# Relative attention on one core: all bias and score products of a slot first, then the values, then both turns

## The chip, the cores and the metric

The program runs on one core of one Trainium2 chip. The metric is the device time of one execution, in microseconds, as the median of three runs. The program is a chain of twelve stages (four attentions and the mixture-of-experts layers around them); the change is in one of them, the relative attention, and the other stages stand as they were.

## The reference, cut to what matters

The input is `x` of shape (8, 512, 128): 8 batches of 512 tokens. The stage has 16 heads of 8 channels.

```
qkv = (x @ Wqkv.T + bqkv).reshape(b, s, h, 3 * hd)
q, k, v = jnp.split(qkv, 3, axis=-1)
content = einsum('bhik,bhjk->bhij', q, k) / scale
offsets = clip(idx[None, :] - idx[:, None], -w, w) + w        # w = 128
rp = einsum('bhik,rk->bhir', q, Wr) + br                      # r = 257 offsets
pos = take_along_axis(rp, offsets)
attn = softmax(content + pos, axis=-1)
out = einsum('bhij,bhjk->bhik', attn, v)
```

## The kernel before, in words

The stage is `relative_attention` (all lines are those of the kernel before). A slot `n` is one batch, four heads and one tile of 128 queries; there are 8 x 16 = 128 slots. The four heads of a slot are two pairs: pair 0 uses rows 0 to 63 of SBUF and of TensorE's array (32 for a head), pair 1 rows 64 to 127. A slot has five kinds of TensorE work:

- `biases_of` (L3340, products L3350, L3354, L3358): the relative biases of one pair, three rounds of two products, up to 383 columns. They are made `AHEAD` = 6 slots early. ScalarE copies pair 0 (L3483) and VectorE pair 1 (L3605) into SBUF, SyncE stores the rows to DRAM (`store_biases`, L3195) and loads them back skewed, so that each query's row is shifted to its place (`load_biases`, L3204, into `pos`).
- `scores` (L3370, L3374, and L3379 to L3387 for the keys beyond the window): query times key of one pair, two or five rounds, made `LEAD` = 3 slots early. VectorE adds `pos`, writes the sum to `t` and takes the row's highest value (`highest`, L3596).
- `turned` (L3397): eight transposes of `t` by the identity, then the max products (L3403), two of 512 columns, which subtract the row's highest value from the turned scores. ScalarE takes the exponential of a turned pair into `pT` (`probabilities`, L3489).
- `values` (L3420): 32 products of the slot before (`BEHIND` = 1), probabilities times values.
- `misc`, the side products: in odd slots the highest values are turned into rows (L3439), in seven of eight even slots a projection of the next batch (L3431, L3434) or the turned output of the last one (L3445).

The first three kinds write to PSUM through a ring of three buffers `psR` of two banks each. `ring` numbers the blocks in the order in which TensorE makes them, and `room` makes a block wait until the block three places ahead of it has been read: a score block by `max_done` (VectorE), a turned block by `exp_done` (ScalarE), a bias block by `rel_taken_a` or `rel_taken_v`.

The order of the work is written out by hand, one loop over `n` for each engine. On TensorE a slot goes: biases, scores and turn of pair 0, the odd slots' side product, the values, then biases, scores and turn of pair 1, and the even slots' side product. With six blocks a slot and three buffers, biases always stand in buffer 0, scores in 1, turned scores in 2. All engines take their instructions in order, so whatever stands behind a waiting one waits too.

Of the kernel before, what the change touches and what calls it, by code (L numbers as in the profile page):

```python
# [13 lines left out]
NB, T, D = 8, 512, 128  # L14
# [2978 lines left out]
def relative_attention(nc, name, W, xnt, X, PR, SPREAD):  # L2993
# [4 lines left out]
    AHEAD, LEAD, BEHIND = 6, 3, 1  # L2998
# [10 lines left out]
    def live(n):  # L3009
        return 0 <= n < NS  # L3010

    def task(n):

        if n % 2:
            pair = (n + 1) // 2
            return ("m", pair) if 0 <= pair < NS // 2 else None
        kind, b = EVEN.get(n % SLOTS), n // SLOTS
        if kind == "t":
            return (kind, (b - 1) * TILES + (n % SLOTS - 6) // 2) if 0 <= b - 1 < NB else None
        return (kind, b + 1) if kind and 0 <= b + 1 < NB else None  # L3020
# [8 lines left out]

    ring, misc_used = {}, {}  # L3030
    for n in range(FIRST, LAST):
        for pair in range(2):
            for kind, u in (("R", n + AHEAD), ("S", n + LEAD), ("T", n)):
                if live(u):
                    ring[kind, u, pair] = len(ring)
        if task(n):
            misc_used[task(n)] = len(misc_used)
    ring_order = list(ring)

    with Stage(nc, name) as st:  # L3040
# [95 lines left out]
        with nc.Block() as block:  # L3136
# [184 lines left out]
            def _(pe):  # L3321
# [125 lines left out]
                    ins.then_inc(misc_ready, 1)  # L3447

                for n in range(FIRST, LAST):
                    if live(n + AHEAD):  # L3450
                        biases_of(n + AHEAD, 0)
                    if live(n + LEAD):
                        scores(n + LEAD, 0)
                    if live(n):
                        turned(n, 0)
                    if n % 2 and task(n):
                        misc(n)
                    if live(n - BEHIND):
                        values(n - BEHIND)
                    if live(n + AHEAD):  # L3460
                        biases_of(n + AHEAD, 1)
                    if live(n + LEAD):
                        scores(n + LEAD, 1)
                    if live(n):
                        turned(n, 1)
                    if n % 2 == 0 and task(n):
                        misc(n)

            @block.scalar
            def _(a_):  # L3470
                a_.wait_ge(const_in, 16 * NCN)
                for j in range(2):
                    a_.activation(bkf[:, j:j + 1], bk[:], ACT.Identity, bias=far[:, j:j + 1], scale=HD ** -0.5
                                  ).then_inc(bias_ready, 1)
                a_.wait_ge(bias_ready, 2)

                def take_biases(n):

                    c = biases(n % 4)
                    a_.wait_ge(rel_ready, 2 * n + 1)  # L3480
                    if n >= 2:
                        a_.wait_ge(rel_stored[(n - 2) % 4], 16 * ((n - 2) // 4 + 1))
                    a_.copy(rp[:, n % 2, 0:2, 0:c], psR[ring["R", n, 0] % RING][:, :, 0:c]).then_inc(rel_taken_a, 1)  # L3483

                def probabilities(n, pair):
                    a_.wait_ge(turned_ready, 2 * n + pair + 1)
                    if n >= PTB:
                        a_.wait_ge(values_done, n - PTB + 1)
                    a_.activation(pT[:, n % PTB, 2 * pair:2 * pair + 2], psR[ring["T", n, pair] % RING][:], ACT.Exp  # L3489
                                  ).then_inc(exp_done, 1)  # L3490

                def gather(n):

                    b, m, it = spot(n)
                    a_.wait_ge(values_done, n + 1)
                    if b >= 2:
                        a_.wait_ge(out_done, TILES * (b - 1))
                    a_.copy(oU[:, b % 2, m], psO[:]).then_inc(heads_out, 1)

                def rows(n):  # L3500
                    pair = task(n)[1]
                    a_.wait_ge(misc_ready, misc_used["m", pair] + 1)
                    if pair >= 2:
                        a_.wait_ge(turned_ready, 4 * (pair - 1))
                    a_.copy(mrow[:, pair % 2].rearrange("p k i -> p (k i)"), psX[:, 0:256]).then_inc(rows_ready, 1)
                    a_.wait_ge(rows_ready, pair + 1)
                    a_.sem_inc(misc_free, 1)

                def misc(n):
                    kind, b = task(n)  # L3510
                    if kind == "q":
                        a_.wait_ge(misc_ready, misc_used[kind, b] + 1)
                        if b >= 1:
                            a_.wait_ge(parts_done, 3 * b - 2)
                        a_.activation(whole[:, 0], psX[:], ACT.Identity, bias=bq[:, 0:1]).then_inc(whole_done, 1)
                        a_.wait_ge(whole_done, 3 * b + 1)
                        a_.sem_inc(misc_free, 1)
                    elif kind == "k":
                        a_.wait_ge(misc_ready, misc_used[kind, b] + 1)
                        if b >= 1:  # L3520
                            a_.wait_ge(parts_done, 3 * b)
                        a_.activation(whole[:, 1], psX[:], ACT.Identity, bias=bkf[:, 0:1], scale=HD ** -0.5
                                      ).then_inc(whole_done, 1)
                        a_.activation(whole[:, 2, 0:T // 2], psX[:, T // 2:T], ACT.Identity, bias=bkf[:, 1:2],
                                      scale=HD ** -0.5).then_inc(whole_done, 1)
                        a_.wait_ge(whole_done, 3 * b + 3)
                        a_.sem_inc(misc_free, 1)

                for n in range(FIRST, LAST):
                    if live(n + AHEAD):  # L3530
                        take_biases(n + AHEAD)
                    if live(n):
                        probabilities(n, 0)
                    if n % 2 and task(n):
                        rows(n)
                    if live(n - BEHIND) and (n - BEHIND) % 4 == 3:
                        gather(n - BEHIND)
                    if live(n):
                        probabilities(n, 1)
                    if n % 2 == 0 and task(n):  # L3540
                        misc(n)

            @block.vector
            def _(v):
# [87 lines left out]
                        v.tensor_tensor(xo[:, it], o[:, it % 2], xt[:, it], ALU.add).then_inc(out_done, 1)  # L3632

                for n in range(FIRST, LAST):
                    if live(n + LEAD):
                        highest(n + LEAD, 0)
                    if live(n + AHEAD):
                        take_biases(n + AHEAD)
                    if live(n + LEAD):
                        highest(n + LEAD, 1)  # L3640
                    if n % 2 == 0 and task(n):
                        misc(n)
# [1343 lines left out]
```

## Time and profile before

| | |
|---|---|
| median of 3 runs | 5035.83 us |
| lowest, highest | 5035.33, 5109.89 us |
| span of the profiled execution | 5141.8 us |
| mean granted TensorE clock of it | 0.779 |
| TensorE products busy | 3630.8 us, 71% of the span |
| VectorE, ScalarE, GpSimd busy | 49%, 33%, 34% |

The profiled execution is one execution of its own; its span runs from its first to its last instruction, and the profile tells no time around it. It lies 106 us over the median of the timed runs. TensorE's end times are modelled, so its starts are what is read. A granted clock of 1.00 is 2.4 GHz and one of 0.50 is 1.2 GHz.

### The profile page before, as it was taken

What the parts mean: (1) busy time and instruction counts of PE and PEld (TensorE: products, weight loads), DVE (VectorE), ACT (ScalarE), POOL (GpSimd) and SP (SyncE); (2) the same over time, 40 slices, a digit from 0 to 9 for tenths busy, and PEclk for the clock granted to TensorE, in tenths of its full rate; (3) what the DMA queues carried; (4) which work ended last, traced back from release to release, by engine and by line L of the source; (5) the groups of instructions that cost most, each with busy time, mean ns of one, the idle gap of its engine ahead of it and who ended that gap; (6) DMA issues with size and microseconds to landing.
All of it is one profiled execution on the core that took longest, in us unless ns stands there. A gap on an engine that the chain in (4) does not pass through costs nothing. (4 is left out here: it accounts for less than half of the span.)

```text
span 5141.8 us, 78397 instructions
## 1 busy us (share of the span) xinstructions
PE 3630.8 (71%) x26871; PEld 2271.8 (44%) x26910; DVE 2498.4 (49%) x6284; ACT 1689.8 (33%) x3293; POOL 1745.0 (34%) x2260
## 2 busy tenths in 40 slices
PE   7917999999887586389898486354535572888655
PEld 4904556666567364234343265252235350222234
DVE  4524335555543375544544365633343813777671
ACT  1703334444335121244444121232104110655411
POOL 4852112222158253433332144452026151211114
PEclk9956559988988697589999698667657655999855
DMA  4537558887644204122321302332033342111124
GB/s 146 81 78 213 162 166 244 254 241 223 193 123 51 69 11 132 43 67 53 75 54 39 84 9 90 97 88 65 0 105 63 93 96 81 56 62 60 61 81 96
DMA packets 476660, 515.10 MB, mean 100 GB/s; under 512 B 46166, under 2 KB 434076, under 8 KB 473948
## 3 DMA queue, kind: packets, MB, share of 16 engines
q1 hardware_dynamic: 397724, 432.65, 28.6%
q0 software_dynamic: 75104, 71.31, 7.7%
q10 hardware_dynamic: 3456, 6.29, 0.3%
q8 instruction: 217, 3.56, 0.3%
q14 instruction: 159, 1.30, 0.1%
HBM read 304.19 MB, written 236.21 MB: 105 GB/s over the span
## 5 line engine op out<-in xcount | busy, mean ns | idle before, releaser
L3489 ACT ACTIVATE a_pT<-a_psR 128x1024 f32<-128x1024 f32 x256 | 262.3, 1024 | 525.6 <-PE a_psR L3403 525.6
L3596 DVE CUSTOM_DVE_ANT_0 a_t<-a_psR,a_pos 128x512 f32<-128x512 f32 x512 | 332.3, 687 | 211.0 <-PE a_psR L3374 79.3
L1704 DVE TENSOR_REDUCE a_mx<-a_psR 128x2 f32<-128x1024 f32 x256 | 301.0, 1219 | 99.9 <-PE a_psR L1543 88.4
L3397 PE MATMUL a_psR<-a_ident,a_t 128*128 128x128 f32 x2048 | 339.2, 319 | 7.2 <-ACT a_pT L3489 6.0
L1635 ACT ACTIVATE a_pT<-a_psR 128x1024 f32<-128x1024 f32 x256 | 261.1, 1025 | 220.8 <-PE a_psR L1561 217.5
L3397 PEld LDWEIGHTS a_psR<-a_ident,a_t 128*128 128x128 f32 x2048 | 267.4, 162 | 102.0 <-issue 59.4
L3289 POOL CAST a_mz<-a_mx 128x8 bf16<-128x8 f32 x64 | 13.9, 218 | 755.1 <-DVE a_mx L3596 686.0
L4373 POOL DMA_INDIRECT X<-m_ys,m_xi x156 | 244.8, 1570 | 56.0 <-issue 44.6
L3605 DVE COPY a_rp<-a_psR 128x766 f32<-128x766 f32 (+1 forms) x128 | 113.7, 889 | 285.9 <-PE a_psR L3358 277.3
L1230 DVE TENSOR_REDUCE a_mx<-a_psR 128x1 f32<-128x512 f32 (+1 forms) x256 | 147.4, 618 | 169.2 <-PE a_psR L1012 168.6
L938 POOL TENSOR_SCALAR_AFFINE_SELECT a_pT<-a_pT 128x256 f32<-128x256 f32 (+1 forms) x192 | 104.4, 544 | 336.4 <-ACT a_pT L1117 330.6
L1117 ACT ACTIVATE a_pT<-a_psR 128x384 f32<-128x384 f32 (+1 forms) x384 | 181.1, 524 | 113.4 <-PE a_psR L1032 97.8
L2012 PE MATMUL a_psS<-a_prB,a_ident 128*128 128x256 f32 x512 | 142.0, 441 | 62.1 <-DVE a_prB L2171 62.1
L1055 PE MATMUL a_psO<-a_pT,a_va 128*64 128x512 f32 (+3 forms) x1024 | 185.4, 463 | 0.5 <-ACT a_oU L1124 0.5
L4455 PE MATMUL m_psG<-m_bT,m_wg 128*128 128x128 f32 x1248 | 171.6, 281 | 1.4 <-ACT m_bT L4505 0.7
L3420 PE MATMUL a_psO<-a_pT,a_va 128*32 128x128 f32 x4096 | 164.9, 311 | 1.1 <-ACT a_pT L3489 1.1
L1557 PE MATMUL a_psR<-a_qA,a_kA 32*128 32x512 bf16 x512 | 98.7, 390 | 86.6 <-ACT a_pT L1635 86.5
L4365 POOL DMA_INDIRECT XS<-m_rows,m_sloti x128 | 123.7, 966 | 102.9 <-DVE m_gt L4592 64.5
L4455 PEld LDWEIGHTS m_psG<-m_bT,m_wg 128*128 128x128 f32 x1248 | 155.2, 195 | 5.0 <-issue 3.4
L320 PE MATMUL p_psY<-p_ident,p_y 128*128 128x128 f32 x96 | 26.8, 434 | 183.9 <-DVEq L259 183.9
L2012 PEld LDWEIGHTS a_psS<-a_prB,a_ident 128*128 128x128 f32 x512 | 113.2, 226 | 87.3 <-issue 38.0
L4007 ACT COPY m_wg<-m_wall 128x392 f32 (+1 forms) x156 | 88.7, 568 | 163.2 <-DVE m_ys L4185 66.6
(560 smaller groups left out, 9299.3 us busy)
## 6 DMA issues: line engine op xcount, KB each, us to landing
PR<-a_rp SPq DMA_DIRECT2D x96, 766.0 KB, 5.5
a_pos<-PR SPq DMA_DIRECT2D x64, 768.0 KB, 6.7
a_pos<-PR SPq DMA_DIRECT2D x64, 512.0 KB, 6.2
a_spreadi<-INV SPq DMA_DIRECT2D x32, 512.0 KB, 8.0
PR<-a_rp SPq DMA_DIRECT2D x32, 510.0 KB, 5.1
XS<-in_XS_fill_dram SPq DMA_DIRECT2D x6, 2574.0 KB, 13.4
m_xs<-XS SPq DMA_DIRECT2D x24, 528.0 KB, 5.5
r_wgu<-in_L_wgu_dram SPq DMA_DIRECT2D x64, 192.0 KB, 2.4
```

Source lines behind the costliest of these rows:

```text
L1055: ins = pe.matmul(psO[64 * e:64 * e + 64, 128 * j:T], va[:, s, j, h:h + DV], pT[:, buf, e, at[j]:at[j] + L], start=(j == 0), stop=(j == 3))
L1117: a_.activation(pT[:, n % PTB, e, 0:L], psR[x % RING][:, 0:L], ACT.Exp).then_inc(exp_done, 1)
L1230: ins = v.tensor_reduce(mx[:, P % 2, it, e:e + 1], psR[x % RING][:, 0:L], AX.X, ALU.max, negate=True)
L1635: a_.activation(pT[:, n % PTB, 2 * pair:2 * pair + 2], psR[x % RING][:], ACT.Exp).then_inc(exp_done, 1)
L1704: v.tensor_reduce(mx[:, u // 4 % 2, u % 4, 2 * pair:2 * pair + 2], psR[x % RING][:], AX.X, ALU.max, negate=True).then_inc(max_done, 1)
L2012: ins = pe.matmul(psS[u % 2][:, j * 256:(j + 1) * 256], ident[:], prB[:, u % 2, 2 * j:2 * j + 2, :, d * HEADS:(d + 1) * HEADS], start=(d = ...
L3397: pe.matmul(ps[:, e, j * 128:(j + 1) * 128], t[:, n % 4, 2 * pair + e, j * 128:(j + 1) * 128], ident[:], start=(j == 0), stop=False, is_tr ...
L3420: ins = pe.matmul(psO[32 * g:32 * g + 32, it * 128:(it + 1) * 128], va[:, b % 2, j, 16 * h:16 * h + 32], pT[:, n % PTB, g, j * 128:(j + 1) ...
L3489: a_.activation(pT[:, n % PTB, 2 * pair:2 * pair + 2], psR[ring["T", n, pair] % RING][:], ACT.Exp).then_inc(exp_done, 1)
L3596: v.tensor_tensor_reduce(out=t[:, n % 4, g], in0=psR[ring["S", n, pair] % RING][:, e], in1=pos[:, it, g], scale=1.0, scalar=-3e38, op0=ALU ...
L4373: pool.indirect_dma_start(out=full, out_offset=bass.IndirectOffsetOnAxis(ap=xi[:, j:j + 1], axis=0), in_=ys[:, j], in_offset=None, compute ...
L4455: ins = pe.matmul(psH[j % 2][:, c * 128:(c + 1) * 128], wg[:, j % 4, c * 128:(c + 1) * 128], bT[:, j % 2], start=True, stop=True)
```

## The change

TensorE's slot becomes: biases of both pairs, scores of both pairs, the side product (odd or even), the values of the slot before, then turn and max products of pair 0 and of pair 1. The numbering of the ring follows, so each of its three buffers now holds all kinds in turn. On ScalarE both exponentials stand at the end of a slot, behind the side work and the copy of the heads; on VectorE the bias copy stands ahead of both pairs' max instead of between them. SyncE, GpSimd and all sizes are as before.

```diff
     for n in range(FIRST, LAST):
-        for pair in range(2):
-            for kind, u in (("R", n + AHEAD), ("S", n + LEAD), ("T", n)):
+        for kind, u in (("R", n + AHEAD), ("S", n + LEAD), ("T", n)):
+            for pair in range(2):
                 if live(u):
                     ring[kind, u, pair] = len(ring)
...
                 for n in range(FIRST, LAST):          # TensorE
-                    if live(n + AHEAD):
-                        biases_of(n + AHEAD, 0)
-                    if live(n + LEAD):
-                        scores(n + LEAD, 0)
-                    if live(n):
-                        turned(n, 0)
-                    if n % 2 and task(n):
+                    for pair in range(2):
+                        if live(n + AHEAD):
+                            biases_of(n + AHEAD, pair)
+                    for pair in range(2):
+                        if live(n + LEAD):
+                            scores(n + LEAD, pair)
+                    if task(n):
                         misc(n)
                     if live(n - BEHIND):
                         values(n - BEHIND)
-                    if live(n + AHEAD):
-                        biases_of(n + AHEAD, 1)
-                    if live(n + LEAD):
-                        scores(n + LEAD, 1)
-                    if live(n):
-                        turned(n, 1)
-                    if n % 2 == 0 and task(n):
-                        misc(n)
+                    for pair in range(2):
+                        if live(n):
+                            turned(n, pair)
...
                 for n in range(FIRST, LAST):          # ScalarE
                     if live(n + AHEAD):
                         take_biases(n + AHEAD)
-                    if live(n):
-                        probabilities(n, 0)
                     if n % 2 and task(n):
                         rows(n)
+                    if n % 2 == 0 and task(n):
+                        misc(n)
                     if live(n - BEHIND) and (n - BEHIND) % 4 == 3:
                         gather(n - BEHIND)
                     if live(n):
+                        probabilities(n, 0)
                         probabilities(n, 1)
-                    if n % 2 == 0 and task(n):
-                        misc(n)
...
                 for n in range(FIRST, LAST):          # VectorE
-                    if live(n + LEAD):
-                        highest(n + LEAD, 0)
                     if live(n + AHEAD):
                         take_biases(n + AHEAD)
                     if live(n + LEAD):
+                        highest(n + LEAD, 0)
                         highest(n + LEAD, 1)
```

How a slot in the middle of the stage stands on TensorE before (psR0 to psR2 are the three buffers of the ring; an `x` behind a row counts equal instructions):

```order
L3370 MATMUL a0_4_psR1<-a0_4_lA,a0_4_qA 128x512 x2
L3374 MATMUL a0_4_psR1<-a0_4_lB,a0_4_qA 128x512 x2
L3397 MATMUL a0_4_psR2<-a0_4_ident,a0_4_t 128x128 x8
L3403 MATMUL a0_4_psR2<-a0_4_mrow,a0_4_minus 128x512 x2
L3439 MATMUL a0_4_psX<-a0_4_ident16,a0_4_mz 128x128 x2
L3420 MATMUL a0_4_psO<-a0_4_pT,a0_4_va 32x128 x16
L3350 MATMUL a0_4_psR0<-a0_4_wA,a0_4_qA 128x383 x2
L3354 MATMUL a0_4_psR0<-a0_4_wB,a0_4_qA 128x383 x2
L3358 MATMUL a0_4_psR0<-a0_4_wC,a0_4_plus 128x383 x2
L3370 MATMUL a0_4_psR1<-a0_4_lA,a0_4_qA 128x512 x2
L3374 MATMUL a0_4_psR1<-a0_4_lB,a0_4_qA 128x512 x2
L3397 MATMUL a0_4_psR2<-a0_4_ident,a0_4_t 128x128 x8
```

And the same slot on TensorE now, from its start:

```order
L3350 MATMUL a0_4_psR0<-a0_4_wA,a0_4_qA 128x383 x2
L3354 MATMUL a0_4_psR0<-a0_4_wB,a0_4_qA 128x383 x2
L3358 MATMUL a0_4_psR0<-a0_4_wC,a0_4_plus 128x383 x2
L3350 MATMUL a0_4_psR1<-a0_4_wA,a0_4_qA 128x383 x2
L3354 MATMUL a0_4_psR1<-a0_4_wB,a0_4_qA 128x383 x2
L3358 MATMUL a0_4_psR1<-a0_4_wC,a0_4_plus 128x383 x2
L3370 MATMUL a0_4_psR2<-a0_4_lA,a0_4_qA 128x512 x2
L3374 MATMUL a0_4_psR2<-a0_4_lB,a0_4_qA 128x512 x2
L3370 MATMUL a0_4_psR0<-a0_4_lA,a0_4_qA 128x512 x2
L3374 MATMUL a0_4_psR0<-a0_4_lB,a0_4_qA 128x512 x2
L3439 MATMUL a0_4_psX<-a0_4_ident16,a0_4_mz 128x128 x2
L3420 MATMUL a0_4_psO<-a0_4_pT,a0_4_va 32x128 x16
```

The second bias block has moved from behind the values to behind the first, into buffer 1; the score blocks stand in buffers 2 and 0, and the turns, which follow the values, in 1 and 2.

What the score blocks wait for on TensorE before (in brackets the semaphores of a wait):

```order
L3403 MATMUL a0_4_psR2<-a0_4_mrow,a0_4_minus 128x512 x2
L3350 MATMUL a0_4_psR0<-a0_4_wA,a0_4_qA 128x383 [waits a0_4_rel_taken_v]
L3350 MATMUL a0_4_psR0<-a0_4_wA,a0_4_qA 128x383
L3354 MATMUL a0_4_psR0<-a0_4_wB,a0_4_qA 128x383 x2
L3358 MATMUL a0_4_psR0<-a0_4_wC,a0_4_plus 128x383 x2
L3370 MATMUL a0_4_psR1<-a0_4_lA,a0_4_qA 128x384 [waits a0_4_max_done]
L3370 MATMUL a0_4_psR1<-a0_4_lA,a0_4_qA 128x384
```

And now, in the two score blocks of a slot on TensorE:

```order
L3358 MATMUL a0_4_psR1<-a0_4_wC,a0_4_plus 128x255 x2
L3370 MATMUL a0_4_psR2<-a0_4_lA,a0_4_qA 128x256 [waits a0_4_exp_done]
L3370 MATMUL a0_4_psR2<-a0_4_lA,a0_4_qA 128x256
L3374 MATMUL a0_4_psR2<-a0_4_lB,a0_4_qA 128x256 x2
L3379 MATMUL a0_4_psR2<-a0_4_rA,a0_4_qA 128x256 x2
L3383 MATMUL a0_4_psR2<-a0_4_rB,a0_4_qA 128x256 x2
L3387 MATMUL a0_4_psR2<-a0_4_wC,a0_4_plus 128x256 x2
L3370 MATMUL a0_4_psR0<-a0_4_lA,a0_4_qA 128x256 [waits a0_4_rel_taken_a]
```

The scores' wait for VectorE's max (`max_done`) has become one for ScalarE's exponential (`exp_done`) in the first block and one for ScalarE's bias copy (`rel_taken_a`) in the second.

## Rows read from the trace of the kernel before

**Rows 1.** Windows, whole stage: us; PE, PEld, DVE, ACT, POOL busy; PEclk; DMA share; GB/s.

```profile
428.00:1384.00 956.00, 927.05 (x10130) 581.74 (x10126) 454.48 (x1230) 390.23 (x492) 194.90 (x448) 0.81 0.73 212
```

**Rows 2.** Windows, ScalarE's L3489 alone: us, busy time (count), PEclk, DMA share, GB/s.

```profile
501.00:623.00 122.00, 23.55 (x23) 0.50 0.52 153
654.00:763.00 109.00, 20.48 (x20) 0.50 0.54 159
824.00:912.00 88.00, 27.66 (x27) 1.00 0.83 240
924.00:1018.00 94.00, 29.79 (x30) 1.00 0.86 252
1029.00:1124.00 95.00, 29.78 (x30) 1.00 0.86 251
```

**Rows 3.** Timeline, TensorE, one slot at clock 1.00: start, us, engine, line, count, [idle].

```profile
1060.71 0.34 PE L3350 MATMUL a_psR<-a_wA,a_qA 32*128 32x383 bf16 x2
...
1061.21 0.38 PE L3370 MATMUL a_psR<-a_lA,a_qA 32*128 32x512 bf16 x2
...
1061.74 1.09 PE L3397 MATMUL a_psR<-a_ident,a_t 128*128 128x128 f32 x8
1062.77 0.39 PE L3403 MATMUL a_psR<-a_mrow,a_minus 3*128 3x512 bf16 x2
1062.77 0.33 PE L3350 MATMUL a_psR<-a_wA,a_qA 32*128 32x383 bf16 x2
...
1063.64 0.39 PE L3370 MATMUL a_psR<-a_lA,a_qA 32*128 32x512 bf16 x2 [0.21 <-DVE a_mx L3596]
...
1064.27 1.09 PE L3397 MATMUL a_psR<-a_ident,a_t 128*128 128x128 f32 x8
...
1065.62 1.08 PE L3420 MATMUL a_psO<-a_pT,a_va 128*32 128x128 f32 x32
1066.63 0.34 PE L3350 MATMUL a_psR<-a_wA,a_qA 32*128 32x383 bf16 x2
```

**Rows 4.** Timeline, ScalarE and VectorE, in the same slot.

```profile
1063.20 1.02 ACT L3489 ACTIVATE a_pT<-a_psR 128x1024 f32<-128x1024 f32 x1 [2.32 <-PE a_psR L3403]
...
1064.12 0.79 ACT L3483 COPY a_rp<-a_psR 128x766 f32<-128x766 f32 x1
...
1064.43 0.69 DVE L3596 CUSTOM_DVE_ANT_0 a_t<-a_psR,a_pos 128x512 f32<-128x512 f32 x1 [0.84 <-PE a_psR L3374]
```

**Rows 5.** Timeline, TensorE, one slot at clock 0.50.

```profile
540.70 0.39 PE L3350 MATMUL a_psR<-a_wA,a_qA 32*128 32x255 bf16 x2
...
546.45 1.97 PE L3397 MATMUL a_psR<-a_ident,a_t 128*128 128x128 f32 x8
548.36 0.61 PE L3403 MATMUL a_psR<-a_mrow,a_minus 3*128 3x512 bf16 x2
548.89 1.94 PE L3420 MATMUL a_psO<-a_pT,a_va 128*32 128x128 f32 x32
550.76 0.50 PE L3350 MATMUL a_psR<-a_wA,a_qA 32*128 32x383 bf16 x2
```

**Rows 6.** Timeline, max products and exponential at clock 0.50.

```profile
806.22 0.61 PE L3403 MATMUL a_psR<-a_mrow,a_minus 3*128 3x512 bf16 x2
...
806.87 1.02 ACT L3489 ACTIVATE a_pT<-a_psR 128x1024 f32<-128x1024 f32 x1 [4.80 <-PE a_psR L3403]
```

**Rows 7.** Timeline, TensorE, where the clock fell from 1.00 to 0.50.

```profile
803.49 0.28 PE L3370 MATMUL a_psR<-a_lA,a_qA 32*128 32x256 bf16 x2 [1.63 <-DVE a_mx L3596]
...
915.43 0.28 PE L3370 MATMUL a_psR<-a_lA,a_qA 32*128 32x256 bf16 x2 [2.01 <-DVE a_mx L3596]
```

**Rows 8.** Timeline, TensorE, where the clock rose from 0.50 to 1.00.

```profile
759.20 1.97 PE L3397 MATMUL a_psR<-a_ident,a_t 128*128 128x128 f32 x8
...
761.97 1.53 PE L3420 MATMUL a_psO<-a_pT,a_va 128*32 128x128 f32 x32
763.43 0.34 PE L3350 MATMUL a_psR<-a_wA,a_qA 32*128 32x383 bf16 x2
```

## The prediction

> **What bounds the kernel now.** I read four views in this order: the windows of the stage, the probabilities counted in windows, the timeline of one slot at each clock level, and the timeline where the clock fell and rose. Everything that the change touches lies in one stage, the relative attention (the window from 428 to 1384 us of the span holds all its probabilities).
>
> In the stage TensorE (PE) is the bound: 927 of 956 us busy, VectorE next with 454, granted clock 0.81 on average [rows 1]. The reader is to see that "busy" hides two things. First, the clock: it knows two levels here, 1.00 (2.4 GHz) and 0.50 (1.2 GHz). Two probabilities (L3489) make a slot, so two low stretches give (122 + 109) us over 21.5 slots, 10.74 us a slot, and three high ones (88 + 94 + 95) us over 43.5, 6.37 us [rows 2]. A mean of 0.81 means 38% of 956 us, some 363 us, at the low level: 34 of 128 slots. The check: 128 x 6.37 + 34 x (10.74 - 6.37) = 815 + 149 = 964 us, against 956 measured. So the low clock alone costs some 149 us, and the number of low slots is the first thing to forecast.
>
> Second, a slot is not all work. A high slot without side product runs from 1060.71 to 1066.63, 5.92 us [rows 3]. In it the second scores start at 1063.64, though their bias products needed only 0.50 us from 1062.77: 0.37 us of waiting for a max, since each kind of product has one buffer of its own and hands it from pair to pair. 6.37 - 5.92 leaves 0.45 us a slot for side products (and mixed tile sizes).
>
> **What the change removes.** Row 1062.77 stands twice: the max products of one pair and the bias products of the other start together [rows 3]. They use different quarters of the array's rows, and a pair's products (two quarters) run beside the other pair's. Products of the same pair follow each other, at 0.17 us a round of 383 columns (0.50 us for three rounds) and 0.21 us for 512 (1061.21 to 1061.74 holds two rounds and a step of 0.10 to the turn). In the new order bias, bias, score, score the last round of each block runs beside the first of the next, three times: the four blocks take 0.50 + 0.50 + 0.43 + 0.43 = 1.86 us less 0.17 + 0.17 + 0.21, so 1.31 us, and one step of 0.10 falls away. The overlap of max and bias products stays. No instruction is added or dropped on any engine; DMAs keep their places on SP and POOL.
>
> **What it adds.** Six blocks now go through three buffers in another turn, so each buffer serves all kinds. The first scores take the buffer of the previous slot's second turn and wait for its exponential; the second scores take the buffer of the first biases and wait for ScalarE's copy of them. Both waits hang on one engine in a row. Count from the max products that end a slot (t = 0, where the next biases start too): ScalarE begins the exponential 0.43 later (1062.77 to 1063.20), takes 1.02, and PE starts 0.05 behind it (1064.27) [rows 3, 4]. So the first scores start at 1.50, though the order would let them start at 0.68. ScalarE's bias copy, queued behind that exponential, takes 0.79 [rows 4] and ends at 2.24: the second scores start at 2.29 instead of 1.93. Behind the waiting scores stand on PE the rest of the slot: side product, values, both turns. Nothing hides it.
>
> The new high slot: 2.29 + 0.43 (second scores) + 0.10 (step) + 1.01 (values, 1065.62 to 1066.63) + 1.35 (turn and max products, 1064.27 to 1065.62) + 1.03 (second turn, 1061.74 to 1062.77) = 6.21 us, against 5.92 [rows 3]. Other waits are not late: VectorE's max of a pair begins 0.79 after the pair's first score product (1063.64 to 1064.43 [rows 3, 4]) and takes twice 0.69, so the two pairs are through at 3.7 and 5.1, while their buffers are asked for at 5.2 and 6.2. ScalarE's side work, moved ahead of the exponentials, lies between 2.24 and the first of them at about 5.3 and costs nothing. VectorE's bias copy now stands ahead of both maxima and waits, as before, for the store of the rows two slots older: where that DMA is late, both maxima are late with it. In a steady slot it is not; at a batch change I bound it by a pause like those of [rows 7], 2 us, 16 us in eight batches, inside the range and not in the sum. With the 0.45 of side products, which come after the scores and cover none of the wait: 6.66 us, 128 x 6.66 = 852 us if the clock never fell (before: 815).
>
> The new low slot: products take twice as long, ScalarE does not. Exponential 0.65 after the max products (806.22 to 806.87) [rows 6], plus 1.02 + 0.05: first scores at 1.72, where the order would let them start at 1.28; second scores at 1.67 + 0.79 + 0.05 = 2.51. Then 0.85 + 0.15 (second scores and step, twice the high values, rounded down) + 1.87 + (1.91 + 0.53) + 1.91 = 9.73 us, with turn, max and values products from 546.45 to 550.76; before, such a slot took 10.06 [rows 5]. It gains 0.33, so 10.74 becomes about 10.4. A low slot then costs 3.75 us over a high one, and the stage takes 852 + 3.75 x (low slots).
>
> **How many low slots.** This is not shown by the trace for the new order, so I bound it: none, 852 us, or all 128, 1332 us. The rows: the clock fell where PE stood still next to bias and score products, 1.63 us before 803.49 and 2.01 us before 915.43, where VectorE's max came late [rows 7]; the high stretches of [rows 2] are about a batch long each, so it is one fall a batch. The new high slot stands still there in every slot, 0.82 and then 0.36 us, 1.2 us within the first 2.3. That is less in one piece than at any fall read, more than the 0.37 that the clock now survives: more falls, not surely one a slot. The Trainium skill ("TensorE: Matmul & The Clock Gate", "A second HAM failure mode: psum-queue depth-cycling") says that cycling through PSUM buffers each iteration makes PE pause so often that its clock swings between the two levels; by that rule the falls come and the sum is the one below. The trace agrees in kind (both falls are waits for a buffer), not in length; by the length of the falls read alone the sum would be rival 1's.
>
> The clock rose where PE had run without bias and score products: turns from 759.20, max and side products, values, and at 763.43 products run at the high rate [rows 8]. Values and both turns now stand in one run of 1.87 + 4.35 = 6.2 us at the low level, against 4.3 of turn, max products and values before. So I expect low stretches of about four slots, not the 11 and 10 of [rows 2], and a fall every five high slots or so: 45%, 58 low slots. 852 + 58 x 3.75 = 1070 us (58 is chosen, not read; 34, as now, and 90, seven slots in ten, are the ends that I give it).
>
> **From stage to time.** The profiled span is 5141.8 us and the median of the runs 5035.83, 106 lower, with one run at 5109.89: the profiled execution was a slow draw, and low stretches are what I hold for it. How much of the 106 lies in this stage is not shown. Between 956 us (none of it) and 815 + 70 = 885 (16 low slots, two a batch, at 4.37) I take the middle, 920. Then 1070 - 920 = +150, and 5036 + 150 = 5186 us.
>
> **Rivals.**
> 1. The falls stay what they are, one a batch, and the clock comes back within two or three slots because of the long run of values and turns: 17 low slots, 852 + 64 = 916 us, -4: 5032 us, not slower. For it: the new waits are each shorter than any fall's. It decides if a high slot's two pauses of 0.82 and 0.36 never bring the clock down; with under 45 low slots the result is within 2%.
> 2. The waits are covered, because ScalarE gets to the exponential sooner than I count. Then a high slot is 6.21 less 1.2, 5.0 + 0.45, 128 x 5.45 = 698 us, with 17 low slots at 10.4 - 5.45 some 782: -138, 4898 us. Against it: the buffer numbers and waits in the order, and 0.43 + 1.02 in the rows.
> 3. Turns in a row bring the clock down themselves and it never stays up: 128 low slots, 1332 us, +412: 5448 us. Against it: the rise of [rows 8] came in a run of which 1.9 us were turns. The Trainium skill (same page, "Part 4: PE-mode transpose") says that transposes do not count as PE work in the way of others for the full clock; by that rule this rival has the more weight, and the rise read speaks against it.
>
> That the order changes as described is not in doubt from the instruction order.
>
> **How the numbers follow.** Forecast 0.55, rivals 0.30, 0.05 and 0.10. Faster by over 2% (below 4935; 2% is about what a measurement tells from no change): rival 2 alone, 0.05. Slower (over 5136.5, +101, so over 45 low slots with 920 before): rival 3 and three quarters of the forecast, whose own range of 34 to 90 low slots is 5095 to 5306: 0.51. The rest, 0.44, within 2%. The range: down to rival 1 with 956 us before (4996, cut to 5005), up past the forecast's own end towards rival 3: 5345.
>
> **What would show it right or wrong.** Right: the idle before the score products (L3370) is put down to ScalarE's exponential (first pair) and to its bias copy (second pair), about 0.8 and 0.4 us in slots at clock 1.00; such slots at 6.2 to 7 us; low ones at 9.7 to 10.5; more falls than one a batch, and low stretches of a few slots. Wrong: no idle before the first scores; or high slots under 6 us; or a clock of 0.95 and more through the stage, or of 0.5 throughout.

## The result, and the profile after

| | before | after |
|---|---|---|
| median of 20 runs, us | 5072.07 (5025.99 to 5222.17) | 5078.20 (5058.67 to 5100.96) |
| ratio after / before | | 1.0049, 95% interval 1.0026 to 1.0072 |
| profiled span, us | 5141.8 | 5080.0 |
| stage in the profile (first to last probability), us | 956 | 892 |
| granted clock in the stage | 0.81 | 0.91 |

The change costs half a per cent, far less than the 150 us forecast. The ratio leaves out the slow runs, those more than 1.5 per cent above their kernel's fastest (five of before's twenty, none of the changed kernel's), so it is not the ratio of the two medians. Two things stand out beside the median: the kernel before swings by 196 us from run to run, the changed one by 42; and the profiled execution of before lay near the top of its runs, as a second profile of it shows (e1).

The stage after, in the view and columns of [rows 1], and then stretches without a fall of the clock, counted by ScalarE's probabilities alone as in [rows 2]:

```profile
428.00:1320.00 892.00, 801.37 (x10125) 518.56 (x10124) 448.36 (x1225) 391.98 (x492) 191.91 (x444) 0.91 0.77 226
```

```profile
534.60:592.60 58.00, 18.43 (x18) 1.00 0.77 221
650.70:708.70 58.00, 18.42 (x18) 1.00 0.80 226
998.80:1063.70 64.90, 20.48 (x20) 1.00 0.82 239
1128.50:1179.70 51.20, 16.38 (x16) 1.00 0.81 236
776.90:828.10 51.20, 16.38 (x16) 1.00 0.81 232
```

The five stretches hold 283.3 us and 88 probabilities, 44 slots: a high slot is 6.44 us, beside 6.37 before [rows 2]. At the low level the stage spends 2 x (1 - 0.91) x 892, some 160 us; before it was 363. But 128 x 6.44 is 824, so these 160 us still cost 68.

One high slot of TensorE (start, us, engine, line), in the places of [rows 3], and ScalarE's part of it, as [rows 4]:

```profile
1041.53 0.33 PE L3350 MATMUL a_psR<-a_wA,a_qA 32*128 32x383 bf16 x2
...
1041.74 0.32 PE L3350 MATMUL a_psR<-a_wA,a_qA 32*128 32x383 bf16 x2
...
1043.03 0.39 PE L3370 MATMUL a_psR<-a_lA,a_qA 32*128 32x512 bf16 x2 [0.63 <-ACT a_pT L3484]
...
1043.72 0.39 PE L3370 MATMUL a_psR<-a_lA,a_qA 32*128 32x512 bf16 x2
...
1044.25 0.29 PE L3439 MATMUL a_psX<-a_ident,a_mz 128*128 128x128 bf16 x2
1044.47 1.08 PE L3420 MATMUL a_psO<-a_pT,a_va 128*32 128x128 f32 x32
1045.48 1.09 PE L3397 MATMUL a_psR<-a_ident,a_t 128*128 128x128 f32 x8
...
1047.86 0.33 PE L3350 MATMUL a_psR<-a_wA,a_qA 32*128 32x383 bf16 x2
```

```profile
1041.95 1.02 ACT L3484 ACTIVATE a_pT<-a_psR 128x1024 f32<-128x1024 f32 x1 [0.32 <-PE a_psR L3403]
1042.87 0.79 ACT L3478 COPY a_rp<-a_psR 128x766 f32<-128x766 f32 x1
```

The second biases start at 1041.74 beside the first, which is the overlap. The first scores start 1.50 us into the slot, when the exponential of 1041.95 is through, and the second 2.19 in, when the bias copy is. The slot is 6.33 us with 0.22 of a side product.

The one slot that lies at the low level from its start to all but its end, in a stretch of 17.1 us:

```profile
856.39 0.50 PE L3350 MATMUL a_psR<-a_wA,a_qA 32*128 32x383 bf16 x2
...
858.11 0.50 PE L3370 MATMUL a_psR<-a_lA,a_qA 32*128 32x384 bf16 x2 [0.16 <-ACT a_pT L3484]
...
858.80 0.50 PE L3370 MATMUL a_psR<-a_lA,a_qA 32*128 32x384 bf16 x2
...
865.92 0.33 PE L3350 MATMUL a_psR<-a_wA,a_qA 32*128 32x383 bf16 x2
```

Its first scores start at 1.72, its second at 2.41, and it takes 9.53 us without a side product.

The list of waits of the stage (waiting engine, line, what it waits for: us in total, times, longest). PEld is the weight load that goes ahead of a product, so it shows more of the same pause. First two lines of before, then those of after:

```profile
DVE a_t L3596 <- DMA a_pos<-PR: 38.4, 13, 5.5
...
PE a_psR L3370 <- DVE a_mx L3596: 18.1, 34, 2.1
```

```profile
PE a_psR L3370 <- ACT a_pT L3484: 80.4, 121, 0.8
...
PEld a_psR L3370 <- ACT a_pT L3484: 124.3, 121, 1.1
...
PEld a_psR L3370 <- ACT a_rp L3478: 40.3, 89, 0.6
...
DVE a_t L3590 <- DMA a_pos<-PR: 8.8, 6, 2.2
```

The wait for VectorE's max ahead of the scores is gone, and ScalarE has taken its place: 121 times for its exponential and, by the weight loads, 89 times for its bias copy. VectorE hardly waits for the loaded biases any more, 8.8 us in 6 waits where it was 38.4 in 13.

Where the clock falls, in windows with the columns of [rows 2]:

```profile
998.80:1063.70 64.90, 20.48 (x20) 1.00 0.82 239
1063.70:1067.10 3.40, 0.00 (x0) 0.50 1.01 303
1067.10:1084.10 17.00, 6.14 (x6) 1.00 0.91 292
1084.10:1090.90 6.80, 0.85 (x1) 0.50 0.64 194
1090.90:1094.40 3.50, 1.19 (x2) 0.99 0.02 5
1094.40:1097.80 3.40, 0.00 (x0) 0.50 0.97 258
```

The low stretches are short: 35 of them in the stage's clock record, 25 of 3.4 us, eight of 6.8, one of 17.1, one cut off at the stage's edge. None is the 122 or 109 us of [rows 2]. The first of them on TensorE's timeline:

```profile
1063.59 1.09 PE L3445 MATMUL a_psX<-a_ident,a_oU 128*128 128x128 f32 x4
1064.61 1.94 PE L3420 MATMUL a_psO<-a_pT,a_va 128*32 128x128 f32 x32
1066.48 1.36 PE L3397 MATMUL a_psR<-a_ident,a_t 128*128 128x128 f32 x8
1067.77 0.39 PE L3403 MATMUL a_psR<-a_mrow,a_minus 3*128 3x512 bf16 x2
1068.09 1.09 PE L3397 MATMUL a_psR<-a_ident,a_t 128*128 128x128 f32 x8
```

The values run at the low rate (1.94, as in [rows 5]), the first turn changes over within itself (1.36 lies between 1.97 and 1.09), the second is at the high rate again. The clock fell behind the scores and was back inside the run of values and turns.

### The profile page after: what moved, and what is told of

Same layout as the page of the kernel before. It is cut to its first block and busy times, and to the rows that moved or that the text cites. A ratio compares the mean times of both kernels' runs of the same rounds, so it can differ in the third digit from the quotient of the medians.

```text
span 5080.0 us, 78436 instructions
## 1 busy us (share of the span) xinstructions
PE 3514.8 (69%) x26910; PEld 2209.8 (43%) x26910; DVE 2495.0 (49%) x6284; ACT 1690.5 (33%) x3293; POOL 1741.4 (34%) x2260
## 5 line engine op out<-in xcount | busy, mean ns | idle before, releaser
L3397 PE MATMUL a_psR<-a_ident,a_t 128*128 128x128 f32 x2048 | 308.7, 299 | 0.0
L3397 PEld LDWEIGHTS a_psR<-a_ident,a_t 128*128 128x128 f32 x2048 | 244.9, 152 | 64.5 <-issue 58.8
L4358 POOL DMA_INDIRECT XS<-m_rows,m_sloti x128 | 123.5, 965 | 103.3 <-DVE m_gt L4585 64.9
L3370 PE MATMUL a_psR<-a_lA,a_qA 32*128 32x512 bf16 (+2 forms) x512 | 90.0, 353 | 95.1 <-ACT a_pT L3484 80.4
```

Of the source, the lines that this page charges most:

```text
L3397: pe.matmul(ps[:, e, j * 128:(j + 1) * 128], t[:, n % 4, 2 * pair + e, j * 128:(j + 1) * 128], ident[:], start=(j == 0), stop=False, is_tr ...
```

## The experiments

The table has the stage of each profile: its window and granted clock, the low stretches in the clock record, and the time at the low level in that record; then the median of the runs. Each profile is one execution. In all of them the clock is already low when the stage begins, and the count has that first stretch too, so the falls within the stage are one fewer than the counts here and below (34 after, 6 in e2).

| kernel | stage, us | clock | low stretches | low, us | median, us |
|---|---|---|---|---|---|
| before, as profiled | 956 | 0.81 | 8 | 358 | 5072.07 |
| before again (e1) | 854 | 0.93 | 8 | 115 | 5050.85, one run |
| before, biases a slot further ahead (e11) | 810 | 0.98 | 2 | 34 | 5013.90 |
| after | 892 | 0.91 | 35 | 158 | 5078.20 |
| after, biases a slot further ahead (e12) | 884 | 0.91 | 29 | 152 | 5071.52 |
| copies exchanged (e2) | 799 | 0.97 | 7 | 48 | 4989.59 |
| side product early (e3) | 826 | 0.93 | 25 | 118 | 5029.37 |
| both (e8) | 767 | 0.96 | 8 | 56 | 4961.24 |
| values early (e4) | 742 | 0.94 | 9 | 91 | 4934.05 |
| values early, copies exchanged (e7) | 734 | 0.93 | 8 | 107 | 4929.66 |
| the same, biases further ahead (e10) | 725 | 0.95 | 9 | 76 | 4927.89 |
| turn between the scores (e5) | 882 | 0.92 | 9 | 147 | 5072.06 |
| bias copy twice (e6) | 1022 | 0.85 | 37 | 313 | 5241.82 |
| first wait longer (e9) | 907 | 0.89 | 45 | 207 | 5104.71 |
| pause between the turns (e13), the execution of 5343 us | 1137 | 0.76 | 49 | 554 | 5235.56 |
| bias products three times (e14) | 878 | 0.99 | 8 | 24 | 5073.37 |

What lies outside the stage is nearly the same in all: span less stage is 4186 us in before's profile, 4195 in e1, 4188 after, 4191 in e2, and no more than 4207 in any (e5).

**e1, the kernel before once more.** No edit.

> The kernel before once more, unchanged, for a second draw of its stage. Theory A (the time of the kernel before swings with the number and length of its low clock stretches in this stage): the stage's window is not 956 us again but anywhere between 830 and 950, its granted clock differs from 0.81 by 0.03 or more, and the difference of the spans from 5141.8 is the difference of the stages within 15 us. Rival (the stage is 956 us each time and the swings come from elsewhere): stage 950 to 962, clock 0.81.

```profile
428.00:1282.00 854.00, 820.32 (x10141) 523.14 (x10141) 453.63 (x1230) 390.25 (x492) 195.26 (x448) 0.93 0.81 237
```

Theory A: the stage is 102 us shorter than in the first profile, the span 92.7 shorter. The eight stretches are as many as before; how long the clock stays down is what swings.

**e11 and e12, the bias products one slot further ahead,** alone in the kernel before (e11) and in the changed one (e12).

```diff
-    AHEAD, LEAD, BEHIND = 6, 3, 1
+    AHEAD, LEAD, BEHIND = 7, 3, 1
```

> The kernel before with the bias products one slot further ahead and nothing else. Theory D (its falls begin at late loads of the biases, 53.5 us in 20 waits of VectorE in the second draw, and the swing of its times is how long the clock then stays low): those waits shrink to under 15 us, falls from 8 to three or fewer, stage 815 to 835, 5000 to 5030 and a spread under 60 us. Rival (falls come from elsewhere): the same median as before within 15 us and the same spread of 100 us and more.

> The changed kernel with the bias products one slot further ahead and nothing else. Theory A with D (its falls come from the two waits for ScalarE in each slot, not from late loads, of which it has 8.8 us in 6 waits): 30 falls or more as without it, time within 15 us of 5078. Rival (its falls also start at late loads): falls under 15 and 5020 to 5050.

VectorE's wait for the loaded biases in the second profile of before (the list of waits, whole stage):

```profile
DVE a_t L3596 <- DMA a_pos<-PR: 53.5, 20, 5.6
```

In e11 this line is gone and with it six of the eight low stretches; the time goes to 5013.90, ratio 0.9892 (0.9838 to 0.9947), and its runs span 55 us. So before's falls start where this load is late, one batch after another. In e12 nothing of the kind happens: 29 falls, one short of the 30 expected, and 5071.52, within the 15 us. The changed kernel's falls have another source, and its slower slots had already given the load its time (8.8 us in 6 waits).

**e2, the two bias copies exchanged.** VectorE takes the first pair's, ScalarE the second's; the waits and slices go with them.

```diff
-                    a_.wait_ge(rel_ready, 2 * n + 1)
+                    a_.wait_ge(rel_ready, 2 * n + 2)
...
-                    a_.copy(rp[:, n % 2, 0:2, 0:c], psR[ring["R", n, 0] % RING][:, :, 0:c]).then_inc(rel_taken_a, 1)
+                    a_.copy(rp[:, n % 2, 2:4, 0:c], psR[ring["R", n, 1] % RING][:, :, 0:c]).then_inc(rel_taken_a, 1)
...
-                    v.tensor_copy(rp[:, n % 2, 2:4, 0:c], psR[ring["R", n, 1] % RING][:, :, 0:c]).then_inc(rel_taken_v, 1)
+                    v.tensor_copy(rp[:, n % 2, 0:2, 0:c], psR[ring["R", n, 0] % RING][:, :, 0:c]).then_inc(rel_taken_v, 1)
```

> The changed kernel with the two bias copies exchanged between ScalarE and VectorE: the second scores then wait for VectorE's copy of the first biases, which is not queued behind an exponential. Theory A (the two waits of the first and second scores for ScalarE, about 0.8 and 0.4 us a slot, are real costs of the changed kernel): the idle time before the second scores goes from 43 us to under 10, the first wait stays, high slots become 0.35 us shorter, 128 x 0.35 = 45 us: 5078 becomes about 5035. Rival (the wait is hidden or comes back later in the slot): within 10 us of 5078.

```profile
PEld a_psR L3370 <- ACT a_pT L3484: 124.0, 121, 1.1
...
PEld a_psR L3370 <- DVE a_rp L3599: 7.5, 9, 1.8
```

The second wait went and the first stayed, as expected. The gain is 89 us, twice the 45: the falls went from 35 to 7 as well. The wait of 40 us cost about as much again through the clock, with 110 us less at the low level.

**e3, the side product into the first wait, and e8, the same with the copies exchanged.**

```diff
                             biases_of(n + AHEAD, pair)
+                    if task(n):
+                        misc(n)
                     for pair in range(2):
...
                             scores(n + LEAD, pair)
-                    if task(n):
-                        misc(n)
```

> The changed kernel with the side product moved from behind the scores to ahead of them, into the wait for the exponential. Theory A: a side product of about 0.45 us on average lies within a wait of 0.8 us, so nearly all of it is hidden: about 110 slots x 0.4 = 44 us, 5078 becomes about 5035, and the idle before the first scores falls from 80 to about 40 us; falls of the clock get fewer, not more. Rival (the wait's length does not matter because the clock's falls decide): within 10 us of 5078, with as many falls as in the changed kernel (38 in the stage).

> The exchanged copies with the side product ahead of the scores (values stay in their place). Theory A (each of the two waits has its own price, and what stands still less lets the clock fall less): the first wait goes from 124 us by the weight loads (exchange alone) to about 70, no second wait, about ten falls or fewer: 4990 becomes about 4940. Rival (the order of the side product costs what it hides, since its parts from GpSimd come late): within 10 us of 4990.

e3 gained 49 us, near theory A's 44, and its falls went only from 35 to 25, with the two waits down to 68 and 35 us by the weight loads. e8 came to 4961, 28 below e2 where 50 were expected, with 8 falls.

**e4, values early, and e7, the same with the copies exchanged.** The order is bias, bias, values, score, score, side product, turn, turn.

```diff
-    AHEAD, LEAD, BEHIND = 6, 3, 1
+    AHEAD, LEAD, BEHIND = 6, 3, 2
...
                             biases_of(n + AHEAD, pair)
+                    if live(n - BEHIND):
+                        values(n - BEHIND)
                     for pair in range(2):
...
-                    if live(n - BEHIND):
-                        values(n - BEHIND)
```

> The changed kernel with the value products taken one slot later (two slots behind the turns) and moved between the bias and the score products, so that 1.0 us of work lies in the wait for the exponential. Theory A: the first wait goes wholly, the second stays; a high slot goes from 6.2 to about 5.3 us, and without the pause the clock falls less: stage about 770 us, time 4960 to 4990. Rival B (the run of values and two turns is what brings the clock back; broken up, low stretches become as long as in the kernel before, 40 to 120 us): waits go but the stage is 850 to 950, time 5035 or more. Rival C (VectorE's maxima become the bound): the next bias products wait for a max in every slot and the gain is under 50 us.

> Values early and the two bias copies exchanged, both edits together. Theory A (the two waits are separate costs): the wait of the second scores for ScalarE's copy (23 us in the stage with values early alone) goes too, 4934 becomes about 4915. Rival C (VectorE's maxima are the bound by now): the waits turn into waits for a max, within 10 us of 4934.

e4 is 144 us faster than the changed kernel, more than theory A's 88 to 118: its stage is 742 us where 770 were. Nine falls are left, about one a batch, and with the values out of the run before the turns five of them last 13.7 us: theory A for the waits and the time, and a part of B in the length, though far from its 40 to 120 us. e7 has the waits of the scores nearly gone, but not the 19 us expected of it; 4929.66 is within rival C's bound, and part of its mechanism shows: the turns wait 55 us for VectorE's max by the weight loads, 40 in e4. Like e4 and e10 it beats both kernels: ratio to before 0.9689 (0.9656 to 0.9723).

**e10, e7 with the biases further ahead.** The edit is that of e11.

> Values early and exchanged copies, and the bias products one slot further ahead (AHEAD 7 in place of 6), so that the store and load of the biases through DRAM have a slot more. Theory D (the falls that are left, about one a batch with 107 us at the low level, begin where VectorE waits for the loaded biases, 45 us in 17 waits): VectorE's waits for that load go to under 10 us, low time halves, 4930 becomes 4880 to 4905. Rival (the queue of the batch's other loads decides, not the lead): within 10 us of 4930.

The rival: 2 us. VectorE's wait for the loaded biases is gone, and its copy, which waits for a store of biases two slots older to leave its buffer, has taken it over. The list of waits:

```profile
DVE a_rp L3601 <- DMA PR<-a_rp: 56.0, 22, 6.4
...
ACT a_rp L3480 <- DMA PR<-a_rp: 32.4, 14, 5.1
```

**e5, a turn between the two scores.** Values and both turns no longer stand in one run.

```diff
-                    for pair in range(2):
-                        if live(n + LEAD):
-                            scores(n + LEAD, pair)
+                    if live(n + LEAD):
+                        scores(n + LEAD, 0)
+                    if live(n):
+                        turned(n, 0)
                     if task(n):
                         misc(n)
                     if live(n - BEHIND):
                         values(n - BEHIND)
-                    for pair in range(2):
-                        if live(n):
-                            turned(n, pair)
+                    if live(n + LEAD):
+                        scores(n + LEAD, 1)
+                    if live(n):
+                        turned(n, 1)
```

The buffers follow in the same order (the ring's table is changed with it).

> The changed kernel with its values and turns pulled apart: bias, bias, first scores, first turn, side product, values, second scores, second turn. The first turn takes the buffer of the first biases and waits for ScalarE's copy in place of the second scores, so a high slot is 6.2 us as in the changed kernel by the sum of its waits. Theory A (values and both turns in one run bring the clock back within a slot): the run is broken, low stretches become longer than the 3.4 to 6.8 us of the changed kernel (10 us and more), mean clock in the stage under 0.88, time over 5100. Rival B (low stretches are short because the pauses that bring the clock down are short): stretches stay 3.4 to 6.8 us, time within 15 us of 5078. Rival C (what brings the clock down is the wait of the second scores right behind the first): that wait is gone, falls go from 38 to about ten, and the time is 5030 to 5050.

Each theory has a part: nine stretches (C), four of the eight that begin in the stage 17 to 37.5 us long (A) and four 3.4 (B), and the time of B, not C's 5030 to 5050; the clock of 0.92 is not A's. The longest stretch without a fall and two of the long low ones, in windows with the columns of [rows 1]:

```profile
530.80:858.50 327.70, 303.79 (x4002) 189.36 (x4000) 185.01 (x495) 153.44 (x195) 81.19 (x184) 1.00 0.84 248
858.50:882.40 23.90, 23.58 (x188) 13.29 (x186) 7.32 (x20) 6.53 (x8) 0.87 (x4) 0.50 0.66 191
1131.60:1169.10 37.50, 37.02 (x292) 22.46 (x292) 12.79 (x34) 9.21 (x12) 9.54 (x18) 0.50 0.65 184
```

Yet TensorE pauses here too, by the weight loads 97 us ahead of the first scores and 48 ahead of the first turns, where the changed kernel has 124 and 40; by the products' own rows it is 50 us against 80.

**e6, ScalarE's bias copy done twice,** first into a spare tile that nothing reads.

```diff
+                    a_.copy(spare[:, n % 2, :, 0:c], psR[ring["R", n, 0] % RING][:, :, 0:c])
                     a_.copy(rp[:, n % 2, 0:2, 0:c], psR[ring["R", n, 0] % RING][:, :, 0:c]).then_inc(rel_taken_a, 1)
```

> The changed kernel with ScalarE's bias copy done twice (once into a spare tile first), which makes the wait of the second scores longer by one copy, 0.79 us at 383 columns and 0.58 at 255, 0.74 on average. Theory A (the wait is on the path, and each such wait also brings the clock down at times): 128 x 0.74 = 95 us from the wait alone, 5173, and more falls than 38 on top of it, 5180 to 5260; low stretches stay at 3.4 to 6.8 us because the run of values and turns is untouched. Rival (the wait is partly hidden, since the first exponential of the next slot is what counts): under 50 us, 5130 or less.

5241.82, in theory A's range; the second wait is 115.5 us in 121 times by the weight loads, 75 more than after. The stretches are 37, hardly more than the 35 after, where the theory had over 38, and not all are short: 14 of them last 13.7 or 17.1 us, though values and turns stand in one run. That run does not bring the clock back at once whatever the pauses.

**e9, the first wait longer,** by a spare copy ahead of the second exponential, on top of e2.

```diff
+                    if pair == 1:
+                        a_.copy(spare[:, n % 2, :, 0:255], psR[ring["T", n, pair] % RING][:, :, 0:255])
                     a_.activation(pT[:, n % PTB, 2 * pair:2 * pair + 2], psR[ring["T", n, pair] % RING][:], ACT.Exp
```

> The kernel with the exchanged copies, and on ScalarE a spare copy of 255 columns a head (0.58 us) ahead of each slot's second exponential: the wait of the first scores grows from about 1.0 to 1.55 us in one piece, the second scores still wait for nothing. It stands still longer than the changed kernel does in its two pieces. Theory A2 (the falls of the clock come from the second wait, behind the first scores, not from the sum of the waits): falls stay at about ten, 128 x 0.58 = 74 us are added to 4990, time 5055 to 5075. Rival B2 (the sum of the waits decides): 38 falls or more, time 5100 to 5180.

Theory A2 fails: 45 stretches, with no second wait at all. The first wait grew from 124 to 182.6 us (the weight loads), and 115 us were lost for these 59.

**e13 and e14, on top of e2: a pause in another place, and more products without a pause.** In e14 each bias block's products are done three times, and the last write holds the same values.

```diff
                     pe.wait_ge(max_done, 4 * n + 2 * pair + 2)
+                    if pair == 1:
+                        pe.wait_ge(exp_done, 2 * n + 1)
```

```diff
+                    for again in range(3):
                         for e in range(2):
...
```

> The kernel with the exchanged copies, and in each slot the second turn waits for the first exponential: a pause of about 1.1 us in another place, between the two turns, larger than the 0.6 us that brought 45 falls ahead of the first scores. Theory E (what counts is the stretch from the second turn to the next values, in which only bias and score products stand, with what it holds of waits; it is 2.5 us here as with the exchange alone): falls stay at ten or fewer, 128 x 1.1 = 141 us are added to 4990: 5120 to 5140. Theory F (the sum of the pauses in a slot counts, wherever they stand): 40 falls or more and 200 us or more at the low level, 5190 to 5260.

> The kernel with the exchanged copies, and each block of bias products done three times over (the same values written again): no pause is left ahead of the scores, but the stretch of bias and score products grows from 2.5 to about 3.8 us. A slot grows by about 1.35 us, 173 us in all, 5163. Theory E (the stretch counts, busy with such products or standing still): 35 falls or more, 150 us or more at the low level, 5210 to 5300. Theory F (pauses count): with no pause ahead of the scores falls are ten or fewer, 5145 to 5175.

The list of waits of e13, and the stage's window of e14:

```profile
PE a_psR L3399 <- ACT a_pT L3486: 155.3, 128, 1.6
PE a_psR L3370 <- ACT a_pT L3486: 68.7, 121, 0.8
```

```profile
431.00:1309.00 878.00, 854.43 (x13028) 580.81 (x13026) 448.51 (x1225) 405.15 (x492) 191.67 (x443) 0.99 0.78 230
```

Theory E fails on both sides. A pause between the turns costs 246 us over e2, of which the pause itself is 155. The 49 stretches are of the profiled execution, which took 5343 us; the other four took 5226 to 5236, and of these there is only the clock over the whole span, 0.79 against 0.804 in e2. From that, 2 x 0.21 x 5234 - 2 x 0.196 x 4990 is some 240 us more at the low level, an estimate; the count of their falls is not shown. More bias products leave 8 stretches and a clock of 0.99, with 2900 more products. They cover the first wait wholly; the second scores still wait for VectorE's copy, 19 us in 90 times (51 by the weight loads). The time of e14 was 5073 where F had 5145 to 5175: I had added the products without taking off the first wait, which they cover.

## Why the prediction was wrong

**The waits were right.** First scores at 1.50 us into a slot (forecast 1.50), second at 2.19 (2.29), both put down to ScalarE as forecast. The 0.10 between the last two is the copy, whose row starts 0.10 before the exponential's ends (1041.95 + 1.02 against 1042.87).

**The high slot was mis-sized by a little.** 6.44 us against 6.66 on average, and 6.11 (6.33 less the side product) against 6.21 in the full one. That is 128 x 0.22 = 28 us of the stage. The low slot was about right too: 9.53 us against 9.73, first scores at 1.72 as forecast, second at 2.41 against 2.51. The overlap of the blocks and the new waits cancel almost to nothing: 6.44 after, 6.37 before.

**The step that failed is the number and length of the low stretches:** "low stretches of about four slots", "a fall every five high slots or so", 58 low slots. The falls came oftener than that, 35 of them, and they lasted less than a slot. 58 slots of 10.4 us would be 603 us at the low level; it was 160. The term came out as 68 us (892 - 824), against 58 x 3.75 = 218, so 150 too much. With the 28 above this is the whole of 1070 - 892 = 178.

The direction, read from [rows 8], is borne out in part: the clock does come back within the longer run of values and turns. Its size was chosen, not read. e5, which takes the run apart, has four stretches of 17 to 37.5 us where the changed kernel has 3.4 and 6.8 and a single 17.1; e6 shows that the run is not all, since with longer pauses the stretches grow with the run untouched. Why most stretches end so soon, and the falls come so often, stays open beyond that.

**The base was off the other way.** 5036 was the median of three runs; that of twenty is 5072.07. With some 4188 us outside the stage, before's stage in a median run is about 884, not 920, and what lies outside was taken as 5036 - 920 = 4116. These 72 us offset part of the 178: 5186 - 178 + 72 = 5080, against 5078.20. That this lies inside the stated range is owed to the range's width and to errors that offset each other, and in that it is luck.

**The rivals.** Rival 1's result was the nearer (916 us of stage, 17 low slots, against 892 and what 160 us make, some 15), though not its reason: the falls did not stay one a batch. Rivals 2 and 3 are out by the waits and by the clock of 0.91. The rule from the Trainium skill that rival 3 leaned on ("TensorE: Matmul & The Clock Gate", "Part 4: PE-mode transpose") does not show itself here: the clock rose inside a turn (the row of 1066.48), and a stretch of 64.9 us at 1.00 is made of slots with two turns each. The rule on cycling through PSUM buffers (same page, "A second HAM failure mode: psum-queue depth-cycling") is borne out in kind, with 35 swings between the two levels, though e2 goes through the same three buffers and has 7; what the swings cost, 68 us, the rows tell.

**Where the gain went, and what stays open.** The overlap of the blocks was paid back by the waits for ScalarE, and those cost twice, once as time and once by the clock: e2 gives 89 us back for 40 us of wait, e9 loses 115 for 59. Longer pauses of TensorE cost the clock, ahead of the scores (e9) and, by the clock of the whole span, between the turns (e13); more bias products do not (e14). The sum of the pauses does not order all of them, though: by the weight loads e3 has 103 us ahead of its scores and 25 low stretches, e2 has 131 and 7, and e5 has 145 in all and 9, with 327.7 us without a fall. In e2 the second scores run beside the first, in e3 alone behind another wait; whether that is the difference was not tried. What decides when the clock falls and when it comes back is shown only in part, by these runs and by e5 and e6.

## What to carry to other kernels

Price a new wait twice where TensorE's clock swings in the profile: its own length, and what the falls it brings cost. The second is not to be guessed from a few falls in one profile; it was the term with the widest bounds here, and the one that missed. When a reordering closes a ring of buffers, look which engine's queue releases each buffer: giving the two bias copies to the other engines gained 89 us without touching TensorE's order, and work put into the wait (the values, a slot later) 144 us. And a base from three runs of a kernel that swings by 196 us carries an error of its own.

## What the hardware showed that was not expected

The clock fell and was back within 3.4 us, less than one slot, 25 times in one stage. A pause of 1.2 us a slot between two turns, where TensorE is otherwise busy with full 128-row work, costs the clock as one ahead of the scores does (over the whole span 0.79 against 0.804 without it). And 2900 more bias products of 32 and fewer rows, put where TensorE had waited for the exponential, cost 84 us but no clock: the stage is at 0.99, against 0.97 in e2.
